# Attention and expert layers on one core: transfers of the expert stage reordered, the inner norm moved forward, the last expert's end rebuilt

## The diff under test

- SyncE: in the loop over the experts the residual tokens of expert e - 1 are loaded after the weights of e + 1, not those of expert e ahead of them, and the factor row moves to the loop's start. The factors lie token by token in another order in DRAM, so that a partition writes 16 bytes in one piece; VectorE reads the row with that order.
- ScalarE: the third w1 piece moves from step 2 to step 1; the inner norm of the next expert goes ahead of the last w2 piece. VectorE: in the last expert the norm of the result before moves from step 6 to step 5.
- The last next layer: its bias enters the PSUM sum as a matmul with two rows, ahead of the products; the products with the first half of K are issued before the second half of y is ready. ScalarE applies GELU straight from PSUM. The rates of the norm are made for two tiles at a time; ScalarE normalises three tiles, VectorE the fourth, and tile 3 is stored ahead of tile 2.

Semaphore declarations and places of new tiles in SBUF are left out below.

```diff
...
+        last_order = (0, 1, 3, 2)
...
         out_v = out.rearrange("(m e t p) d -> m e p t d", m=2, e=NX, p=P)
-        ratios_v = ratios.rearrange("(t p) -> p t", p=P)
+        ratios_v = ratios.rearrange("(p t) -> p t", t=TH)
...
                 wait_apart(sp, (x0_loaded, 16), (ratio_ready, e + 1), (ratio_loaded, 16 * e))
-                with nc.allow_non_contiguous_dma(reason="512 floats, one for each token"):
-                    sp.dma_start(ratios_v, ratio[:, :, 0]).then_inc(ratio_stored, 16)
+                sp.dma_start(ratios_v, ratio[:, :, 0]).then_inc(ratio_stored, 16)
...
             store_half(1)
-            load_residual(0)
             load_ratio(2)
-            sp.wait_ge(x2_stored, 32 * B)
             load_x(3)
             load_w1(2)
             load_w2(2)
+            load_residual(0)
             store_ratio(3)
             store(0)
-            load_residual(1)
-            load_ratio(3)
+            sp.wait_ge(x2_stored, 32 * B)
             with sp.Fori(2, NX - 2) as e:
+                load_ratio(e + 1)
                 load_x(e + 2)
                 load_w1(e + 1)
                 load_w2(e + 1)
+                load_residual(e - 1)
                 store_ratio(e + 2)
                 store(e - 1)
-                load_residual(e)
-                load_ratio(e + 2)
+            load_ratio(NX - 1)
             load_w1(NX - 1)
             load_w2(NX - 1)
+            load_residual(NX - 3)
             store(NX - 3)
             load_residual(NX - 2)
             store(NX - 2)
             load_residual(NX - 1)
-            for t in range(TH):
-                sp.wait_ge(out_ready, NX + t)
+            for i, t in enumerate(last_order):
+                sp.wait_ge(last_dve, i + 1)
                 sp.dma_start(out_v[t // 2, NX - 1, :, t % 2, :], xr[:, t, :]).then_inc(out_stored, 16)
             sp.wait_ge(out_stored, 32 * (NX - 1) + 16 * TH)
...
             expert(NX - 1, False, True, False)
-            for t in range(TH):
-                pool.wait_ge(gstats_ready, NX + t)
-                nc.gpsimd.tensor_tensor(g1[:, t, :], gmv[:, t, 1:2], eps[:, t, :], ALU.add).then_inc(gfin_steps, 1)
-                pool.wait_ge(gfin_steps, NX + t)
-                nc.gpsimd.tensor_tensor(g2[:, t, :], g1[:, t, :], mhalf[:, t, :], ALU.pow).then_inc(g2_ready, 1)
+            for r in range(2):
+                ts = slice(2 * r, 2 * r + 2)
+                pool.wait_ge(gstats_ready, NX + 2 * r + 1)
+                nc.gpsimd.tensor_tensor(g1[:, ts, :], gmv[:, ts, 1:2], eps[:, ts, :], ALU.add).then_inc(gfin_steps, 1)
+                pool.wait_ge(gfin_steps, NX + r)
+                nc.gpsimd.tensor_tensor(g2[:, ts, :], g1[:, ts, :], mhalf[:, ts, :], ALU.pow).then_inc(last_rate, 1)
...
                         w2_high(e, 2)
-                    if f == 2:
                         if not first:
                             w1_high(e, 3)
-                        w2_high(e, 3)
+                    if f == 2:
                         if not last:
                             inner(e + 1)
+                        w2_high(e, 3)
                     if f == 3 and first:
                         act.wait_ge(nw_loaded, 16)
                         nc.scalar.activation(nw_hi[:, :, :], nw_raw[:, :, :], ACT.Copy).then_inc(small_hi, 1)
+                        act.wait_ge(nb_loaded, 32)
+                        act.wait_ge(acc_read, 8 * B)
+                        nc.scalar.activation(minus[:, :], ident[0:2, :], ACT.Copy, bias=-1.0, scale=0.0
+                                             ).then_inc(minus_set, 1)
+                        nc.scalar.activation(nb_hi[:, :], nb_row[0:2, 0, :], ACT.Copy).then_inc(nb_hi_ready, 1)
                     if f == 3 and not first:
                         gelu_out(e - 1)
                     if f == 3 and not last:
...
+            def last_gelu(t):
+                act.wait_ge(next_done, 2 * (NX - 1) + t + 1)
+                nc.scalar.activation(g[:, t, :], M[t][:, 0:H], ACT.Gelu).then_inc(g_ready, 1)
...
+            def last_norm(t):
+                act.wait_ge(last_shift, t // 2 + 1)
+                nc.scalar.activation(g[:, t, :], g[:, t, :], ACT.Identity, bias=gnm[:, t, :], scale=g2[:, t, :]
+                                     ).then_inc(last_normed, 1)
...
+            act.wait_ge(out_ready, NX - 1)
             for t in range(TH):
-                act.wait_ge(g_biased, 2 * (NX - 1) + t + 1)
-                nc.scalar.activation(g[:, t, :], g[:, t, :], ACT.Gelu).then_inc(g_ready, 1)
+                last_gelu(t)
+            for t in range(TH - 1):
+                last_norm(t)
...
                 dve.wait_ge(ratio_loaded, 16 * (e + 1))
-                nc.vector.tensor_tensor(xa[:, k, :], turn_bank(e, k)[:, :], ratio_row[:, :], ALU.mult
+                nc.vector.tensor_tensor(xa[:, k, :].rearrange("d (t p) -> d t p", p=P),
+                                        turn_bank(e, k)[:, :].rearrange("d (t p) -> d t p", p=P),
+                                        ratio_row[:, :].rearrange("d (p t) -> d t p", t=TH), ALU.mult
                                         ).then_inc(x4T_ready, 1)
...
+                        dve.wait_ge(nb_hi_ready, 1)
+                        dve.wait_ge(acc_read, 8 * B)
+                        nc.vector.scalar_tensor_tensor(nb_pair[:, :], nb_hi[:, :].bitcast(f32), ident[0:2, 1:2],
+                                                       nb_row[0:2, 0, :], ALU.mult, ALU.subtract
+                                                       ).then_inc(nb_split, 1)
                     if f == 3 and not first:
                         gstats(e - 1)
                     if f == 3 and not last:
...
                         xstats(e + 2)
-                    if f == 6 and not first:
+                    if f == (5 if last else 6) and not first:
                         gnorm(e - 1)
                     if f == 6 and not last:
                         w1_low(e + 1, 0)
...
                                                ).then_inc(y_ready, 1)
-            dve.wait_ge(out_ready, NX - 1)
...
-            def last_bias(t):
-                dve.wait_ge(next_done, 2 * (NX - 1) + t + 1)
-                nc.vector.tensor_tensor(g[:, t, :], M[t][:, 0:H], nb_row[:, 0, :], ALU.add).then_inc(g_biased, 1)
...
+            def last_aggregate(t):
                 dve.wait_ge(gstats_raw, NX + t)
                 nc.vector.bn_aggr(gmv[:, t, :], graw6[:, t, :]).then_inc(gstats_ready, 1)
...
-            def last_result(t):
-                dve.wait_ge(g2_ready, NX + t)
-                nc.vector.tensor_scalar(g[:, t, :], g[:, t, :], gmv[:, t, 0:1], g2[:, t, :],
-                                        ALU.subtract, ALU.mult).then_inc(gn_ready, 1)
-                dve.wait_ge(gn_ready, NX + t)
-                dve.wait_ge(xr_loaded, 32 * NX)
-                nc.vector.tensor_tensor(xr[:, t, :], xr[:, t, :], g[:, t, :], ALU.add).then_inc(out_ready, 1)
...
-            last_bias(0)
-            last_bias(1)
+            def last_offset(r):
...
+                ts = slice(2 * r, 2 * r + 2)
+                dve.wait_ge(last_rate, r + 1)
+                nc.vector.scalar_tensor_tensor(gnm[:, ts, :], gmv[:, ts, 0:1], -1.0, g2[:, ts, :], ALU.mult, ALU.mult
+                                               ).then_inc(last_shift, 1)
...
+            def last_add(t):
+                nc.vector.tensor_tensor(xr[:, t, :], xr[:, t, :], g[:, t, :], ALU.add).then_inc(last_dve, 1)
...
             last_stats(0)
-            last_bias(2)
             last_stats(1)
-            last_bias(3)
-            last_result(0)
+            last_aggregate(0)
+            last_aggregate(1)
             last_stats(2)
             last_stats(3)
-            last_result(1)
-            last_result(2)
-            last_result(3)
+            last_offset(0)
+            last_aggregate(2)
+            last_aggregate(3)
+            dve.wait_ge(xr_loaded, 32 * NX)
+            dve.wait_ge(last_normed, 1)
+            last_add(0)
+            dve.wait_ge(last_normed, 2)
+            last_add(1)
+            last_offset(1)
+            nc.vector.tensor_scalar(g[:, TH - 1, :], g[:, TH - 1, :], gmv[:, TH - 1, 0:1], g2[:, TH - 1, :],
+                                    ALU.subtract, ALU.mult).then_inc(last_normed_dve, 1)
+            dve.wait_ge(last_normed_dve, 1)
+            last_add(3)
+            dve.wait_ge(last_normed, TH - 1)
+            last_add(2)
...
+            def last_bias(t):
...
+                nc.tensor.matmul(M[t][:, 0:H], minus[:, :], nb_pair[:, :], start=True, stop=False)
...
+            def last_next_high(t):
+                ts = slice(t * P, (t + 1) * P)
+                nc.tensor.matmul(M[t][:, 0:H], y_hi[:, 0, ts], nw_lo[:, 0, :], start=False, stop=False)
+                nc.tensor.matmul(M[t][:, 0:H], y_hi[:, 0, ts], nw_hi[:, 0, :], start=False, stop=False)
...
+            def last_next(t):
+                ts = slice(t * P, (t + 1) * P)
```

(29 more changed lines are left out.)

## What the kernel has to compute

```python
x = x + layernorm(attn(layernorm(x)))
x = x + layernorm(ffn(layernorm(x)))

# attn: xn = layernorm(x)*ln_w + ln_b;  u, v, base = split(silu(xn @ uv_w.T + uv_b))
#       q, k = rope(base*gamma + beta);  kernel = square(relu(q k^T/sqrt(128) + bias))
#       out = (u * (kernel @ v)) @ o_w.T + o_b + x
def ffn(x):                                   # 8 experts, 512 tokens each
    xa = (layernorm(x)*ln_g + ln_b) @ attn_w + attn_b + x
    for each expert e, on its own 512 tokens:
        h = gelu(xa @ w1[e] + b1[e])          # 256 -> 1024
        y = h @ w2[e] + b2[e]                 # 1024 -> 256
        out = gelu(y @ next_w + next_b)       # 256 -> 256
    return out
```

## Where the time went without the edit

| | us |
|---|---|
| median of 3 runs | 636.18 (632.4 to 637.37) |
| the profiled execution | 635.78, its span 634.0 |
| TensorE matmul busy | 612.2 (97%) |
| VectorE, ScalarE, GpSimd busy | 479.7 (76%), 384.1 (61%), 301.1 (48%) |
| mean granted TensorE clock, 420 to 450 us, 450 to 480, 480 to 510 | 1.00, 0.95, 1.00 |

### Its profile

The page is one execution under the profiler, slowest core; times in us unless marked ns, Lnnn a source line. Parts: engine busy times, 40 slices in busy tenths (PEclk is TensorE's granted clock), DMA queues, the critical chain, the costliest instruction groups (busy, mean ns, idle before and its releaser), DMA issues.

```text
span 634.0 us, 9665 instructions
## 1 busy us (share of the span) xinstructions
PE 612.2 (97%) x3004; PEld 510.9 (81%) x3004; DVE 479.7 (76%) x904; ACT 384.1 (61%) x664; POOL 301.1 (48%) x359
## 2 busy tenths in 40 slices
PE   7999999999999999999999999999999999999993
PEld 7877888878888878888878878888877878887882
DVE  5879957978767978677978787978594858576756
ACT  4783617681727582636575236677866786968661
POOL 4872904874115874016762022674462546362422
PEclk9999999999999999999999999999998999999998
DMA  8103002012002021001033134456656475875302
GB/s 265 58 1 100 2 0 68 1 37 96 3 0 68 1 70 63 0 0 66 0 122 110 18 102 70 161 57 193 78 180 82 159 85 170 119 146 159 102 1 99
DMA packets 45250, 49.32 MB, mean 78 GB/s; under 512 B 6432, under 2 KB 40992, under 8 KB 45216
## 3 DMA queue, kind: packets, MB, share of 16 engines
q1 hardware_dynamic: 44512, 47.97, 30.2%
q10 hardware_dynamic: 704, 0.93, 0.6%
HBM read 40.10 MB, written 8.80 MB: 77 GB/s over the span
## 4 chain that ended last, share of the span: by engine, by line
PE 71%; DMA 8%; POOL 7%; ACT 5%; DVE 5%; issue 3%; SPq 1%; POOLq 0%; ACTq 0%; DVEq 0%
PE A L59 14%; PE A L61 14%; PE A L60 14%; PE W L59 10%; PE W L61 9%; PE W L60 9%; DMA out<-xr 4%; DMA ratio_row<-ratios 3%; POOL xr L692 1%; DMA xin<-in_x 1%; PE W L1624 1%; POOL e L673 1%; DVE h_lo L1463 1%; DVE xraw L1422 1%; ACT l L985 1%
## 5 line engine op out<-in xcount | busy, mean ns | idle before, releaser
L842 ACT ACTIVATE kn_hi<-W 128x512 fp32r<-128x512 f32 x64 | 38.2, 596 | 109.7 <-DVE W L1288 109.4
L59 PE MATMUL A<-kn_hi,v_lo 128*128 128x512 f32 x256 | 99.9, 390 | 0.0
L61 PE MATMUL A<-kn_hi,v_hi 128*128 128x512 f32 x256 | 99.7, 390 | 0.0
L60 PE MATMUL A<-kn_lo,v_hi 128*128 128x512 f32 x256 | 99.7, 390 | 0.0
L1463 DVE TENSOR_TENSOR h_lo<-h,h_hi 128x512 fp32r<-128x512 f32 x64 | 48.1, 760 | 48.0 <-ACT h L1015 48.0
L1014 ACT ACTIVATE h_hi<-A,b1c 128x512 fp32r<-128x512 f32 x64 | 44.4, 693 | 43.4 <-PE A L61 38.2
L1283 DVE SCALAR_TENSOR_TENSOR kt<-W,bias 128x512 f32<-128x512 f32 x64 | 43.9, 686 | 31.5 <-PE W L61 31.2
L697 POOL TENSOR_TENSOR w_lo<-w_raw,w_hi 128x512 fp32r<-128x512 f32 x32 | 46.3, 1451 | 39.4 <-ACT w_hi L1041 39.3
L1274 DVE TENSOR_TENSOR kn_lo<-W,kn_hi 128x512 fp32r<-128x512 f32 x64 | 43.9, 686 | 17.5 <-ACT kn_hi L842 16.4
L59 PEld LDWEIGHTS A<-kn_hi,v_lo 128*128 128x128 f32 x256 | 48.0, 188 | 10.8 <-issue 0.6
L61 PEld LDWEIGHTS A<-kn_hi,v_hi 128*128 128x128 f32 x256 | 48.1, 188 | 10.2
(11 more groups left out here) (226 smaller groups left out, 1724.1 us busy)
## 6 DMA issues: line engine op xcount, KB each, us to landing
w_raw<-in_w SPq DMA_DIRECT2D x16, 1024.0 KB, 8.1
xres<-in_x SPq DMA_DIRECT2D x8, 512.0 KB, 3.6
x_dram<-xres SPq DMA_DIRECT2D x8, 512.0 KB, 3.0
xf<-x_dram SPq DMA_DIRECT2D x16, 256.0 KB, 4.6
xr<-x_dram SPq DMA_DIRECT2D x16, 256.0 KB, 2.9
out<-xr SPq DMA_DIRECT2D x14, 256.0 KB
xin<-in_x SPq DMA_DIRECT2D x3, 1024.0 KB, 5.8
ratio_row<-ratios SPq DMA_DIRECT2D x8, 256.0 KB, 5.1
```

The costliest lines, as they stand in the source:

```text
L59: nc.tensor.matmul(out, w_lo, x_hi, start=start, stop=False)
L60: nc.tensor.matmul(out, w_hi, x_lo, start=False, stop=False)
L61: return nc.tensor.matmul(out, w_hi, x_hi, start=False, stop=stop)
L842: nc.scalar.activation(kn_hi[:, n % KR, :], W[n % 2][:, :], ACT.Copy).then_inc(kn_hi_ready, 1)
```

## A guess before measuring

TensorE, busy for 97% of the span, was taken as the bound, with only short waits and the tail to win. The terms summed to -9.7 us, taken as -9.2 from 636.18: 627.0 us, range 622.0 to 632.0.

## Timing with the edit

Faster: a run takes 1.3% less time than it did.

The changed kernel took 625.98 us (median of 4 runs, 625.65 to 626.4), the kernel before 634.29 us beside it (631.42 to 637.37): a ratio of 0.9867, 95% interval 0.9829 to 0.9905. The profiled execution took 626.17 us, its span 624.4, 9.6 us less than before.

What follows compares the result with a forecast made beforehand.

Steps and rivals of the forecast that it cites:

- The collision at 470 us: Experts: late w2 made xa_lo run into GpSimd's addition; TensorE lost 2.4 us, slow clock about 1.5 more; ending it: -3.9.
- The step that gave SyncE's order as the remedy: SyncE's weight loads no longer queue behind the wait for the output store, so they should land in time: -3.9.
- The 16-byte pieces and earlier factor loads: Factor store and loads: they end no wait seen on the path; no gain counted.
- The inner norm: ScalarE's norm for the next expert, run ahead of one w2 piece, ends turning waits of 2.8 us in six experts: -2.5.
- The last h_lo: Last expert: GpSimd's addition falls about 2.7 us earlier, ending TensorE's 1.7 us wait; bias products add about 0.4: -1.3.
- The tail: After the experts: half the next layer's products move into TensorE's wait, VectorE loses four bias additions, ScalarE takes three norms: -2.
- The strongest way to slower: Next experts: faster turning brings the 3.9 us collision in five experts instead of one, 646 us; chance of slower 0.04.

## Afterwards

### Why the prediction was right, and where its sum was not

- **The total.** 627.0 us were forecast with a range of 622.0 to 632.0; the changed kernel took 625.98, where the kernel before took 634.29. The direction and the size hold, the sum behind them only in part, and some of the agreement is luck. The norm's 2.5 us were taken back by a cost that the forecast had at nothing; 1.66 us of two more uneven experts and 0.65 us ahead of the first expert, which the kernel before did not lose in the run with GpSimd's addition held back, filled most of that gap. And the size hangs on the set of executions: in a later set the kernel before took only 629.72 us, and the changed kernel with SyncE's order put back, whose experts take the same time, 626.38, a gain of 3.3 us.
- **Main cause.** In the profiled executions, 9.6 us apart, 5.98 us come from uneven experts of the kernel before and 2.97 from the last expert's end and the tail. Of the 5.98, 4.15 are one collision at 470 us: expert 2 took 32.56 us, where an undisturbed one takes 28.9, and the clock was still low at the start of expert 3. Another 0.93 are expert 6, where VectorE waited 1.06 us for the factor row, and 0.73 expert 4, where TensorE waited 1.15 us for ScalarE's norm; why that norm was late there the record does not show. Late w2 and the late factor row go with the store of the factors in 512 pieces of 4 bytes: SyncE, which works in order, waited up to 8.8 us for the output store behind it, and so issued the factor row late and the next transfers right ahead of the weights. The 16-byte pieces alone, put into the kernel before, made every expert from 1 to 6 even (29.2 to 29.6 us), shortened that wait to at most 2.0 us, and left no wait for weights or factor row.
- **What stays open.** How often the kernel before is uneven is not known: with GpSimd's addition held back until xa_lo is written, so that the two cannot collide, it took 630.09 us, no less than the 629.72 beside it, and two experts were uneven from a late factor row. In that later set the gain of 3.3 us is little more than the end alone, 2.97: the norm's 2.4 us and the 2.3 us that the pieces cost nearly cancel, as the next points show.
- **The collision at 470 us, forecast at -3.9.** Late w2 put VectorE's xa_lo behind GpSimd's 2.40 us addition, and TensorE waited 2.4 us and then ran at a lower clock. The size holds for the profiled execution: 4.15 us over two experts; with VectorE made to write xa_lo behind the addition, five collisions cost 3.5 us each. The step that gave SyncE's order as the remedy was not shown: with the old order put back alone the kernel took 626.38 us, every expert within 0.04 us of the changed kernel's, so beside 16-byte pieces the order is not needed. It is not refuted either: with the 4-byte pieces put back and the new order kept, ScalarE waited 0.3 us once for weights, where the kernel before had 4.7 us of such waits, and no collision came. There the new order or the earlier norm did it; both old order and 4-byte pieces put back was not tried.
- **The 16-byte pieces and earlier factor loads, forecast at nothing ("end no wait that I see on the path").** This step failed, both ways. With the pieces alone the uneven experts ended, as above; one wait of TensorE for h_lo, 0.70 us in expert 6, had been the late factor row's. And the pieces had a price that was not looked for: the row is read four floats apart, the multiplication takes 1.058 us instead of 0.682, twice an expert, and TensorE waits about 0.35 us for the h_lo behind it. With the pieces alone an even expert grew from 28.88 to 29.47 us and the kernel from 629.92 to 632.23; with the 4-byte pieces put back into the changed kernel it fell from 28.94 to 28.30 and the kernel to 623.84, less than the changed kernel as it stands. Of these 0.6 us an expert the waits show a little more than half; where the rest goes the profile does not show.
- **The inner norm, forecast at -2.5.** Right in size: with ScalarE's order put back alone the kernel took 628.75 us against 626.38 beside it, 2.4 us. In the comparison of before and after it cannot be seen, since an even expert takes 28.88 us before and 28.94 after: the slower multiplication takes back what the norm gives.
- **The last h_lo, forecast at -1.3.** It takes 0.69 us instead of 2.26; the stretch from the last h_hi to the last y_hi shrank by 1.07 us. The addition now falls on the h_lo before, which takes 2.29 us, and TensorE does not wait for it.
- **The tail, forecast at -2.** From the last y_hi to the end it is 9.68 us instead of 11.58: -1.90. These two terms were read from the traces alone; no run put the last expert's norm or the tail back by itself.
- **The strongest way to slower**, more collisions by earlier turning, did not come: in the changed kernel xa_lo ends before the addition begins.

### What to carry to other kernels

When the same bytes leave a queue in fewer pieces, look at who reads the new layout: here the transfer's gain in evenness was paid for by an instruction that grew by half on the path. Compare stage by stage (here the time of each expert) before crediting a part of a change: two parts of equal size and opposite sign leave no mark in the total. Then take each part out alone: without its 16-byte pieces this change gave 623.84 us, with them 625.98. Where the executions of one kernel spread over nearly 1% and those of its changed form agree within 0.2%, look for transfers that land just in time.

### What the runs showed of the hardware

- A GpSimd addition kept VectorE waiting until it ended: h_lo, whose operands lie in SBUF, took 0.69 us alone and 2.29 us beside GpSimd's 2.39 us addition, and ended 0.55 us after it (610.62 and 610.07). VectorE's y_lo, which reads PSUM, kept its 0.75 us beside the addition. The Trainium skill, SBUF — State Buffer, Terms, calls this a shared port pair with an exclusive lock, held for the full instruction; the trace agrees.
- A VectorE multiplication of 128x512 floats took 1.058 us with one SBUF operand read four floats apart, 0.682 us with it read in sequence. The Trainium skill, SBUF — State Buffer, Specifications (TRN2), has 16-byte lines, with a penalty for each access that crosses to a new one; the measured 0.376 us for 512 accesses agrees in kind.
- Eight stores of 2 KB, in 4-byte instead of 16-byte pieces, go with 38 to 41 us more of all 16 engines' time (30.2% of 634.0 us less 23.8% of 630.7 with the pieces changed alone; 30.5% of 622.3 less 24.3% of 624.4 with them put back alone), about 5 us a store. The Trainium skill, DMA: Bandwidth & Descriptors, Specifications, asks for 512 B a piece for full rate and has a read-modify-write below; the traces show the slowness, not the mechanism, and both pieces are far below 512 B.
- After TensorE pauses of 2.4 to 2.6 us the granted clock fell to 0.50, its lower level of 1.2 GHz, in three of five cases of one run (after 2.36, 2.60 and 2.56 us) and stayed at 1.00 in two (after 2.56 us each); after the pause of 1.7 us in the last expert of the kernel before it stayed at 1.00.
